# A graph network on eight cores: two buffers for the direction stage's result, and two attention masks in another place

## The diff under test

`y`, `mean_var` and `ln_c` become pairs that are used in turn, so the write of tile t's `y` waits for the norm of tile t - 2 and not for that of t - 1. The last two attention masks are made after the low part of the last piece, ahead of the first tile's finish. No operation is added or taken away.

```diff
-MASKS_AT = (8, 10)
...
-        mean1, mean12, y = sb("mean1", [P, D]), sb("mean12", [P, D]), sb("y", [P, D])
-        stats, mean_var, ln_c = sb("stats", [P, 6]), sb("mean_var", [P, 2]), sb("ln_c", [P, 4])
+        mean1, mean12 = sb("mean1", [P, D]), sb("mean12", [P, D])
+        stats = sb("stats", [P, 6])
+        y, mean_var, ln_c = ([sb(f"{n}{j}", [P, w]) for j in range(2)] for n, w in (("y", D), ("mean_var", 2), ("ln_c", 4)))
...
+                c, mv = ln_c[t % 2], mean_var[t % 2]
                 pool.wait_ge(stats_done, t + 1)
-                pool.tensor_tensor(ln_c[:, 0:1], mean_var[:, 1:2], small[:, 2:3], ALU.add).then_inc(rstd_part, 1)
+                pool.tensor_tensor(c[:, 0:1], mv[:, 1:2], small[:, 2:3], ALU.add).then_inc(rstd_part, 1)
...
                 act.wait_ge(rstd_done, t + 1)
-                act.activation(x_new[:, t, :], y[:], ACT.Identity, bias=ln_c[:, 2:3], scale=ln_c[:, 1:2]).then_inc(normed, 1)
+                act.activation(x_new[:, t, :], y[t % 2][:], ACT.Identity, bias=ln_c[t % 2][:, 2:3], scale=ln_c[t % 2][:, 1:2])\
+                   .then_inc(normed, 1)
...
-                if t >= 1:
-
-                    dve.wait_ge(normed, t)
-                dve.scalar_tensor_tensor(y[:], mean12[:], 0.0, x_tok[:, t, :], ALU.max, ALU.add).then_inc(out_read, 1)
+                if t >= 2:
+
+                    dve.wait_ge(normed, t - 1)
+                dve.scalar_tensor_tensor(y[j][:], mean12[:], 0.0, x_tok[:, t, :], ALU.max, ALU.add).then_inc(out_read, 1)
                 dve.wait_ge(out_read, t + 1)
-                dve.bn_stats(stats[:], y[:]).then_inc(fin_part, 1)
+                dve.bn_stats(stats[:], y[j][:]).then_inc(fin_part, 1)
                 dve.wait_ge(fin_part, 5 * t + 5)
-                dve.bn_aggr(mean_var[:], stats[:]).then_inc(stats_done, 1)
+                dve.bn_aggr(mean_var[j][:], stats[:]).then_inc(stats_done, 1)
...
                 low(n)
-                if n in MASKS_AT:
-                    dve.wait_ge(mask_in, 16)
-                    make_mask(dve, mask, EARLY_MASKS + MASKS_AT.index(n)).then_inc(mask_made, 1)
+
+            dve.wait_ge(mask_in, 16)
+            for t in range(EARLY_MASKS, T):
+                make_mask(dve, mask, t).then_inc(mask_made, 1)
```

More of the change, by code:

```diff
@@ L806, in gpsimd @@
             for t in range(T):
+                c, mv = ln_c[t % 2], mean_var[t % 2]
                 pool.wait_ge(stats_done, t + 1)
-                pool.tensor_tensor(ln_c[:, 0:1], mean_var[:, 1:2], small[:, 2:3], ALU.add).then_inc(rstd_part, 1)
+                pool.tensor_tensor(c[:, 0:1], mv[:, 1:2], small[:, 2:3], ALU.add).then_inc(rstd_part, 1)
                 pool.wait_ge(rstd_part, 3 * t + 1)
-                pool.tensor_tensor(ln_c[:, 1:2], ln_c[:, 0:1], small[:, 0:1], ALU.pow).then_inc(rstd_part, 1)
+                pool.tensor_tensor(c[:, 1:2], c[:, 0:1], small[:, 0:1], ALU.pow).then_inc(rstd_part, 1)
                 pool.wait_ge(rstd_part, 3 * t + 2)
-                pool.tensor_tensor(ln_c[:, 3:4], mean_var[:, 0:1], ln_c[:, 1:2], ALU.mult).then_inc(rstd_part, 1)
+                pool.tensor_tensor(c[:, 3:4], mv[:, 0:1], c[:, 1:2], ALU.mult).then_inc(rstd_part, 1)
                 pool.wait_ge(rstd_part, 3 * t + 3)
-                pool.tensor_tensor(ln_c[:, 2:3], ln_c[:, 3:4], small[:, 1:2], ALU.mult).then_inc(rstd_done, 1)
+                pool.tensor_tensor(c[:, 2:3], c[:, 3:4], small[:, 1:2], ALU.mult).then_inc(rstd_done, 1)
                 if t < T - 1:
@@ L1019, in vector @@
             dve.wait_ge(stats_done, T)
-            dve.scalar_tensor_tensor(y[:], y[:], mean_var[:, 0:1], gamma_row[:], ALU.subtract, ALU.mult).then_inc(fin_part, 1)
+            last = (T - 1) % 2
+            dve.scalar_tensor_tensor(y[last][:], y[last][:], mean_var[last][:, 0:1], gamma_row[:], ALU.subtract, ALU.mult).then_inc(fin_part, 1)
             low(NP + NEXT - 1)
@@ L1024, in vector @@
             dve.wait_ge(rstd_part, 3 * T - 1)
-            dve.scalar_tensor_tensor(x_new[:, T - 1, :], y[:], ln_c[:, 1:2], beta_row[:], ALU.mult, ALU.add).then_inc(new_done, 1)
+            dve.scalar_tensor_tensor(x_new[:, T - 1, :], y[last][:], ln_c[last][:, 1:2], beta_row[:], ALU.mult, ALU.add).then_inc(new_done, 1)
             for n in range(NP + NEXT, NP + NEXT + len(PROJECTED_BEFORE)):
```

## The computation

```python
for j in range(2):                              # kinds of edge 1 and 2
    mask = (adj == j + 1)
    weight = mask / (sum(mask, axis=-1) + 1e-13)
    direct.append(einsum('bnm,bmd->bnd', weight, hid))
out = relu(concatenate(direct) @ W + b) + hid
out = layer_norm(out, gamma, beta)              # eps 1e-5
# the third layer masks its scores with adj == 0
```

## Baseline

| | |
|---|---|
| time, median of 3 runs | 449.15 us (448.63 to 451.06) |
| span of the profiled execution, slowest core | 447.9 us (cores: 445.8 to 447.9) |
| busy, whole span | TensorE 430.5 us (96%), VectorE 349.4 (78%), ScalarE 279.7 (62%), GpSimd 120.5 (27%) |
| chain that ended last, by engine | TensorE 73%, VectorE 12%, DMA 5%, ScalarE 3%, GpSimd 3% |
| mean granted clock of TensorE | 0.993 to 1.000 of full speed |

### One profiled run, no edit

How to read it: one execution, slowest core, us unless ns; L and a number is a source line. 1 busy time by engine, 2 the same in 40 slices (tenths; PEclk the granted TensorE clock), 3 DMA queues, 4 the chain that set the end, 5 groups by cost and what they waited for, 6 DMA issues and landing times.

```text
span 447.9 us, 9665 instructions; the slowest of 8 cores (445.8 to 447.9 us)
## 1 busy us (share of the span) xinstructions
PE 430.5 (96%) x3786; PEld 383.7 (86%) x3786; DVE 349.4 (78%) x712; ACT 279.7 (62%) x486; POOL 120.5 (27%) x203
## 2 busy tenths in 40 slices
PE   6989999999999999899999999999999999999995
PEld 6878688888888887798989998899998899988995
DVE  4669999999999987766756878568676777758776
ACT  4729999999999785617173763444353655546552
POOL 0522072022012402220001767014530055300453
PEclk9899999999999999999999999999999999999998
DMA  7497730110149111423052312500000000000001
GB/s 206 135 220 155 158 93 1 48 51 1 48 132 228 32 38 49 150 84 94 2 176 96 96 48 58 86 1 1 0 1 0 1 2 1 1 0 3 24 25 47
DMA packets 18829, 29.08 MB, mean 65 GB/s; under 512 B 3544, under 2 KB 13152, under 8 KB 18784
## 3 DMA queue, kind: packets, MB, share of 16 engines
q1 hardware_dynamic: 18768, 28.46, 24.5%
q10 hardware_dynamic: 16, 0.00, 0.0%
HBM read 21.11 MB, written 1.05 MB: 49 GB/s over the span
## 4 chain that ended last, share of the span: by engine, by line
PE 73%; DVE 12%; DMA 5%; ACT 3%; POOL 3%; issue 3%; SPq 1%; DVEq 0%; ACTq 0%; POOLq 0%
PE heads_ps_t L1716 11%; PE heads_ps_o L1732 6%; PE heads_ps_s L1690 5%; PE att_ps_t L499 5%; PE att_ps_o L403 5%; PE att_ps_o L405 4%; PE att_ps_o L404 4%; PE att_ps_s L403 4%; PE att_ps_s L404 4%; PE att_ps_s L405 4%; DMA mask<-adj 2%; DVE heads_score L1822 2%; PE mlp_ps_o L2037 2%; PE mlp_ps_o L2035 1%; PE mlp_ps_o L2036 1%
## 5 line engine op out<-in xcount | busy, mean ns | idle before, releaser
L1626 ACT ACTIVATE heads_prob<-heads_score,heads_row_min 128x1024 f32<-128x1024 f32 x64 | 73.6, 1150 | 15.6 <-DVE heads_row_min L1822 14.3
L1822 DVE CUSTOM_DVE_ANT_0 heads_score<-heads_ps_s,bias_bias 128x1024 f32<-128x1024 f32 x64 | 77.7, 1214 | 2.2 <-PE heads_ps_s L1690 2.2
L1716 PE MATMUL heads_ps_t<-ident,heads_prob 128*128 128x128 f32 x512 | 68.1, 275 | 1.7 <-ACT heads_prob L1626 0.9
L1716 PEld LDWEIGHTS heads_ps_t<-ident,heads_prob 128*128 128x128 f32 x512 | 57.9, 140 | 13.7 <-issue 4.7
L345 ACT ACTIVATE att_prob_hi<-att_ps_t 128x512 fp32r<-128x512 f32 x48 | 26.2, 596 | 49.8 <-PE att_ps_t L499 49.8
L1690 PE MATMUL heads_ps_s<-k_stack,q_stack 96*128 96x512 f32 x128 | 44.5, 429 | 1.9 <-DMA k_stack<-mask 1.4
L1828 DVE COPY heads_probT<-heads_ps_t 128x512 f32<-128x512 f32 x64 | 43.9, 687 | 1.9 <-PE heads_ps_t L1716 1.5
L1080 POOL TENSOR_TENSOR bias_bias<-bias_bias,bias_edges 128x1024 f32<-128x1024 f32 x8 | 19.1, 2392 | 97.6 <-DVE bias_bias L1066 97.6
L403 PE MATMUL att_ps_o<-v_hi,att_prob_hi 128*128 128x256 f32 x144 | 41.6, 289 | 0.0
L404 PE MATMUL att_ps_o<-v_lo,att_prob_hi 128*128 128x256 f32 x144 | 40.1, 278 | 0.0
L405 PE MATMUL att_ps_o<-v_hi,att_prob_lo 128*128 128x256 f32 x144 | 40.0, 278 | 0.0
(11 more groups left out here) (352 smaller groups left out, 1160.5 us busy)
## 6 DMA issues: line engine op xcount, KB each, us to landing
bias_bias<-adj SPq DMA_DIRECT2D x8, 512.0 KB, 4.2
mask<-adj SPq DMA_DIRECT2D x4, 1024.0 KB, 6.5
dir_adj_sb<-adj_turned SPq DMA_DIRECT2D x8, 512.0 KB, 3.8
k_stack<-mask SPq DMA_DIRECT2D x12, 256.0 KB, 4.7
q_stack<-mask SPq DMA_DIRECT2D x6, 384.0 KB, 7.2
mask<-L_gnn_w SPq DMA_DIRECT2D x2, 1024.0 KB, 9.5
x_a<-x SPq DMA_DIRECT2D x4, 256.0 KB, 5.3
out<-x_a SPq DMA_DIRECT2D x8, 128.0 KB, 1.7
```

What stands on the lines that cost most here:

```text
L1626: act.activation(prob[n % 2][:], score[n % 3][:], ACT.Exp, bias=row_min[n % 3][:], scale=-1.0, accum_out=sums[g % 3][:, h:h + 1]).then_inc ...
L1716: mm = pe.transpose(bank("turn", n, k)[:, c * P:(c + 1) * P], prob[n % 2][:, at:at + P], ident[:])
L1822: dve.tensor_tensor_reduce(score[n % 3][:], ps_s[n % 2][:], bias.bias[g % 2][:], 1.0, 3.0e38, ALU.add, ALU.min, row_min[n % 3][:]).then_in ...
```

## Forecast, written ahead of the run

The prediction took TensorE to bound this stage and summed 0.7 (low part) + 0.6 (`y`) + 0.5 (turned result) - 0.3 (new wait) = 1.5 us off 449.15. It predicted 447.6 us, range 446.7 to 449.2.

## Measured

Run time stayed within half a per cent, down by 0.35%.

| | before | after |
|---|---|---|
| time, median us | 450.7 (17 undisturbed runs) | 449.16 (20 runs, 447.46 to 451.81) |
| ratio after to before, 95% interval | | 0.9965 [0.9949, 0.9981] |
| span of the profiled execution, slowest core | 447.9 | 447.5 |
| spans by core | 445.8 to 447.9 | 443.7 to 447.5 |

The kernel is faster by 0.35%, about 1.6 us of 450.7 (0.9 to 2.3 by the interval). The three runs known ahead had a median of 449.15 us, which was low for the kernel before: three of its 20 runs are left out as disturbed, and the other 17 have a median of 450.7. Absolute times of different sets of runs are therefore not to be set against each other; the ratio is.

A forecast was written before the change was run, and what follows sets the result against it.

The forecast's parts named there:

- Masks off the queue: On VectorE, two masks moved behind the low parts fall into idle time; TensorE's 0.7 us wait should go nearly whole.
- The ceiling: TensorE's three waits from first aggregation matmul to the attention's first scores, 1.8 us, are all the change can win.
- Two buffers remove the hold, because VectorE waits for the norm: VectorE's 0.66 us wait for ScalarE's norm, in the tile shown, reaches TensorE as 0.6 us; two buffers remove it.
- GpSimd's loop "hardly improves": GpSimd's loop waits only 0.16 us a tile for statistics, so seven tiles win about 1 us, plus the earlier start.
- The end: TensorE's final 0.5 us wait goes only in part; the last pair's turn may take on a new 0.3 us wait.
- The strongest other way: VectorE out of step slows GpSimd's small operations, 0.4 us more in seven tiles, 2.8 us; kernel ends at 450.5 us.
- The time: Whole kernel: 447.6 us from 449.15; faster by over 0.5% chance 0.15, within 0.5% 0.79, slower 0.06.

## Review

### Why the prediction was right on the parts and wrong on the size of one

**The main cause.** With one buffer, ScalarE's norm of a tile released two operations at the same moment: GpSimd's multiplication of that tile by gamma and VectorE's write of the next `y`. Beside the multiplication the write took 0.99 us, alone 0.43. It lay in the ring that paced the tiles, from `y` over statistics, four constants and norm back to `y`. So TensorE started the fifth, sixth and seventh tile 4.2 us behind the one before, where 3.83 us suffice for the 32 aggregation matmuls of a tile. With two buffers the write no longer waits for that norm, so it no longer starts with the multiplication: it took 0.42 us in every tile of the profiled core, and in 61 of 64 tiles of the eight cores. The other three met the multiplication again, two on core 6 (0.97 us each) and one on core 5 (0.71), and these are the two cores whose last aggregation matmul came late, at 43.22 and 43.55 us in place of 42.75 (a late load of adjacency rows had shifted VectorE there and has its share in that delay).

Reckoned from the stage's first projection matmul to the following attention's first turn (medians of eight cores), the second buffers alone gained 1.46 us and the moved masks alone 0.67, against 2.07 for both; of these 2.05 are still there at the end of the core. That the meeting of the two operations is the cause, and not the length of GpSimd's work, was shown with one buffer kept. With beta's addition cut to one column, `y` still took 0.99 us, the same three tiles of TensorE followed each other by 4.20 to 4.29 us, and that distance stayed at 50.35 us, against 50.31 before. With gamma's multiplication cut by as much instead, `y` took 0.43 us in most tiles, TensorE's tiles followed each other by 3.83 to 3.92 us, and the distance fell to 48.28. No run moved the two apart with one buffer and GpSimd's full work.

The Trainium skill, "SBUF — State Buffer", section "Who interferes with whom", says that a VectorE instruction with two SBUF inputs contends with a GpSimd instruction that reads SBUF; the section "SBUF: two separate sides" of the same page says that whichever of the two starts first holds the shared ports for its whole length. The trace agrees: the write of `y` reads two SBUF tensors, started 0.03 us behind the start of the multiplication and ended 0.28 us behind its end. In the last tile it started 0.37 us behind the start, took 0.65 us and again ended 0.28 us behind the end. That rest is shorter than the 0.42 us of a free write, so by these times a part of the write is done before GpSimd's printed end; the runs do not show which part. The section "Who interferes with whom" also says that a VectorE instruction with at most one SBUF input, outside the modes that use two ports, does not contend with GpSimd. The trace agrees there too: the statistics, with one input, took 0.43 us both beside the addition of beta and alone.

**Masks off the queue.** The forecast took a wait of 0.7 us, TensorE's for the last low part of the projected nodes, to come from two masks ahead of it on VectorE: moved behind the low parts, "the 0.7 us should go nearly whole". Right. The wait vanished from the view (the starts of the two matmuls around it lay 0.90 us apart before and 0.30 with the masks alone), the two masks ran in idle time with 1.43 us of it left, and the masks alone gained 0.67 us.

**The ceiling.** The forecast added up the idle time in front of TensorE's matmuls, 0.7 us for the low part, 0.6 for the holds for `y` and 0.5 for the turned result, and called that sum of 1.8 us "all that the change can win". Wrong, and this is the step that failed: the traces gained 2.07 us, and the term of 0.6 us for `y` was half its size. The view of waits counts a wait as idle time of TensorE, and a matmul shown as 0.28 us long covers part of it, although the next one could have started 0.12 us after it. A hold for `y` in the kernel before shows it (core 1):

```profile
251.68 0.28 PE L918 MATMUL dir_ps_o<-dir_y_hi,dir_kind 128*128 128x258 f32 x1
251.80 0.28 PE L919 MATMUL dir_ps_o<-dir_y_lo,dir_kind 128*128 128x258 f32 x1
252.23 0.36 PE L918 MATMUL dir_ps_o<-dir_y_hi,dir_kind 128*128 128x258 f32 x1 [0.15 <-DVE dir_y L984]
```

The starts lie 0.43 us apart in place of 0.12, a loss of 0.31 us, and the view counts 0.15. The three holds that were summed to 0.6 us had starts 0.43, 0.56 and 0.46 us apart, a loss of 1.09 us. Measured with the second buffers alone, the last aggregation matmul moved by 1.24 us (44.61 to 43.37), twice the term of 0.6.

**Two buffers remove the hold, because VectorE waits for the norm.** Right in what it did, incomplete in why. The wait of 0.66 us was seen; that the write behind it was twice as long as it need be was not, though in the same trace the first tile's write took 0.42 us. With one buffer and gamma and beta cut to one column, VectorE still waited 0.39 us for the norm in the tile looked at, and the last aggregation matmul came at 43.36 us, as with two buffers (43.37).

**GpSimd's loop "hardly improves", about 1 us over seven tiles.** GpSimd's own round of a tile is four constants, the norm it waits for, gamma and beta. The gain was a little undersized: from the constants of the first tile to those of the eighth it took 28.94 us before and 27.62 after (medians of eight cores), 1.3 us less. The waits of 0.16 to 0.17 us for late statistics are gone in nearly all tiles.

**The end.** The forecast let the wait of 0.5 us for the turned result go "only in part", yet put it into the sum in full, and took off 0.3 us for a new wait ahead of the last turn. The 0.5 us wait went whole: the next projection followed the last aggregation matmul by 1.38 us before and 0.73 after. The loss came a little larger: the distance from that projection to the attention's first turn grew from 4.32 us to 4.76, as the turn now waits for the last tile's result, which VectorE completes once GpSimd has its scale:

```profile
273.96 0.48 DVE L1029 SCALAR_TENSOR_TENSOR x_b<-dir_y,dir_ln_c,dir_beta_row 128x256 f32<-128x256 f32 x1 [0.88 <-POOL dir_ln_c L812]
```

With GpSimd's multiplication cut to one column that distance was 4.30 us. The profile shows 0.3 us of the loss as a wait of TensorE.

**The strongest other way: VectorE out of step slows GpSimd's small operations, by 0.4 us a tile.** It came at a sixth of that: the first two constants took together 1.12 us in tiles one to five before and 1.19 after (medians of eight cores), so being out of step cost 0.07 us a tile. Being in step had cost VectorE 0.56 us in each write.

**The time.** The forecast was 1.5 us less and 447.6 us, most likely within 0.5%. The ratio of 0.9965 means 1.6 us less, which lies within 0.5% and is yet a real gain. The absolute 449.16 us is 1.6 us above the forecast, at the upper end of its range, because the 449.15 us it was reckoned from, a median of three runs, was 1.5 us low (450.7 in more runs). The agreement of 1.5 with 1.6 us is luck and no proof of the sum: measured in the traces, the terms are 0.59 us for the masks and 1.24 for the buffers at the last aggregation matmul, 0.65 behind it and 0.44 lost ahead of the turn, together 2.0. The timed interval, 0.9 to 2.3 us, holds both 1.5 and 2.0.

### What to carry to other kernels

When one event releases two engines at once, look at the durations of what they start. Here an operation took 0.99 us there and 0.42 elsewhere, and was held by the other one; a second buffer can pay by moving an operation in time, and not only by removing its wait. For pipelined matmuls read the loss from the distance between starts, not from the idle time in front of them. A change of half a per cent or less in one stage is seen best as the distance between two points of that stage on all cores' traces.

### What the runs showed of the hardware

VectorE and GpSimd held each other up in both directions. In the traces of all seven kernels (before, after and the five variants), on all cores, the write of `y` took 0.96 to 1.00 us where it started 0.03 to 0.06 us behind a full multiplication or addition of 128 x 256 values by GpSimd, less where it started later in it (0.65 us at 0.37), and 0.42 to 0.43 us otherwise. Each of the 185 held writes ended 0.28 to 0.29 us behind GpSimd's end, whenever it had started. The other way round, on core 5 of the changed kernel the write came first once, 0.07 us ahead; it took 0.43 us, and the multiplication 0.96 in place of 0.74:

```profile
269.49 0.43 DVE L986 SCALAR_TENSOR_TENSOR dir_y<-dir_mean,x_a 128x256 f32<-128x256 f32 x1
...
269.56 0.96 POOL L821 TENSOR_TENSOR x_b<-x_b,dir_gamma_row 128x256 f32<-128x256 f32 x1 [0.71 <-ACT x_b L848]
```

GpSimd's 128 x 1 power operation took 1.02 us in the first tile of the kernel before, where VectorE made a mask of kind 1 for 0.69 us meanwhile, and 0.55 to 0.60 us in tiles where VectorE made none. The second buffers do not remove this: with them the first tile's power still took 1.02 us beside a mask of kind 1.
